# Item 0's experts, layer norm and channel statistics moved forward on VectorE, with idle products in TensorE's waits

**Trace summary.** How to read it: one execution, slowest core, us unless ns; L and a number is a source line. 1 busy time by engine, 2 the same in 40 slices (tenths; PEclk the granted TensorE clock), 3 DMA queues, 4 the chain that set the end, 5 groups by cost and what they waited for, 6 DMA issues and landing times.

```text
span 199.7 us, 2879 instructions
## 1 busy us (share of the span) xinstructions
PE 153.1 (77%) x866; PEld 95.4 (48%) x872; DVE 142.5 (71%) x708; ACT 81.8 (41%) x178; POOL 57.8 (29%) x100
## 2 busy tenths in 40 slices
PE   7889789898987979692875369301288999999893
PEld 2268569797775737431323135300263476454340
DVE  1663897992099991599997949999888358563571
ACT  4373558100541989528993038211100340633200
POOL 8692100283035720110541263506612102000000
PEclk9987999999999999997599859955575799999999
DMA  6940000000000000000000000000000000008911
GB/s 188 393 183 0 3 0 0 2 3 0 0 2 3 3 0 3 0 2 0 0 5 0 0 0 2 0 0 2 0 0 3 0 0 2 0 12 175 210 35 53
DMA packets 2403, 6.40 MB, mean 32 GB/s; under 512 B 193, under 2 KB 961, under 8 KB 2130
## 3 DMA queue, kind: packets, MB, share of 16 engines
q1 hardware_dynamic: 2240, 6.03, 10.3%
q10 hardware_dynamic: 146, 0.17, 0.5%
HBM read 5.91 MB, written 0.29 MB: 31 GB/s over the span
## 4 chain that ended last, share of the span: by engine, by line
PE 43%; DVE 29%; ACT 14%; POOL 5%; issue 5%; DMA 2%; POOLq 0%; DVEq 0%; ACTq 0%
PE ps L1203 38%; ACT arena L1077 10%; DVE simr L786 3%; DVE candr L803 2%; DVE arena L644 2%; PE ps L1302 2%; POOL gn_sh L344 2%; DVE conv_sb L790 2%; DVE wprod L660 2%; DVE xl L484 2%; DMA x_sb<-x 2%; PE ps L1213 2%; DVE conv_sb L781 2%; DVE bst L473 1%; DVE arena L800 1%
## 5 line engine op out<-in xcount | busy, mean ns | idle before, releaser
L1203 PE MATMUL ps<-idle_work 128*128 128x512 bf16 (+1 forms) x70 | 23.7, 469 | 6.3 <-DVE veps L478 3.5
L1203 PE MATMUL ps<-arena,w_first 128*32 128x256 f32 (+1 forms) x200 | 19.5, 371 | 6.4 <-ACT arena L1077 5.9
L373 POOL TENSOR_TENSOR wprod<-wprod 128x256 f32<-128x256 f32 x20 | 14.2, 729 | 29.8 <-DVE wprod L660 29.8
L1077 ACT ACTIVATE arena<-qrep,kcol 128x256 f32<-128x256 f32 x50 | 20.3, 494 | 0.2
L367 POOL TENSOR_TENSOR rstd<-veps,neg_half 128x2 f32<-128x2 f32 x10 | 7.1, 709 | 43.6 <-DVE veps L478 43.6
L660 DVE TENSOR_TENSOR wprod<-ps,win_w 128x640 f32<-128x640 f32 x20 | 15.5, 817 | 5.7 <-ACT win_w L1008 5.7
L1203 PEld LDWEIGHTS ps<-arena,w_first 128*32 128x32 f32 (+1 forms) x200 | 13.2, 142 | 11.4 <-ACT arena L1077 7.4
L1203 PEld LDWEIGHTS ps<-idle_work 128*128 128x128 bf16 x76 | 8.1, 117 | 17.5 <-issue 8.6
L1203 PE MATMUL ps<-xlT,w_moe 128*128 128x512 f32 x36 | 16.1, 597 | 0.0
L1203 PE MATMUL ps<-w_first,wprod 128*128 128x128 f32 x100 | 13.0, 277 | 0.4 <-POOL wprod L373 0.4
L398 POOL TENSOR_TENSOR arena<-conv_sb 128x64 f32<-128x64 f32 (+5 forms) x28 | 7.2, 296 | 19.1 <-DVE conv_sb L790 19.1
(11 more groups left out here) (241 smaller groups left out, 328.4 us busy)
## 6 DMA issues: line engine op xcount, KB each, us to landing
arena<-gate_dram SPq DMA_DIRECT2D x4, 512.0 KB, 7.9
w_moe<-pack_moe SPq DMA_DIRECT2D x1, 1728.0 KB, 10.4
w_peer<-pack_peer SPq DMA_DIRECT2D x1, 1057.5 KB, 6.7
w_conv<-pack_conv SPq DMA_DIRECT2D x1, 280.0 KB, 3.9
x_sb<-x SPq DMA_DIRECT2D x1, 256.0 KB, 3.6
out<-x1T SPq DMA_DIRECT2D x1, 256.0 KB, 2.1
w_mid<-pack_mid SPq DMA_DIRECT2D x1, 232.0 KB, 3.9
w_first<-pack_first ACTq DMA_DIRECT2D x1, 167.0 KB, 3.1
```

The lines of the kernel that those rows point to most:

```text
L373: nc.gpsimd.tensor_tensor(w[:, 0:2], w[:, 0:2], w[:, 2:4], ALU.add).then_inc(s["wsum_ready"], 1)
L1077: last = nc.scalar.activation(htan[:, b % 2, j, :], qrep[:, batchcols(n)], ACT.Tanh, bias=kcol[:, g:g + 1])
L1203: return nc.tensor.matmul(out, lhsT, rhs, start=start, stop=stop)
```

**Old kernel.**

| | us |
|---|---|
| median of 3 runs | 203.57 (202.52 to 205.77) |
| the profiled execution | 201.38 |
| its span in the trace | 199.7 |
| VectorE busy | 142.5 (71% of the span) |
| TensorE busy, products | 153.1 (77%) |
| ScalarE busy | 81.8 (41%) |
| GpSimd busy | 57.8 (29%) |
| the chain that ended last | 43% TensorE, 29% VectorE, 14% ScalarE, 5% GpSimd |

**Reference program.**

```python
t = t + _L2_ffn_ref(_ln_t(t), ...)       # product-key experts
t = t + _L3_attn_ref(_ln_t(t), ...)      # non-local attention

def _L2_ffn_ref(...):
    ...
    scores, pk_idx = jax.lax.top_k(all_scores, TOPK)
    ...
    h = jax.nn.gelu(h, approximate=False)
    h = jax.nn.softmax(scores, axis=-1) * h
    return jnp.einsum('bnhk,bnhkd->bnd', h, w_up)

def _ln_t(v, eps=1e-05):
    m = jnp.mean(v, axis=-1, keepdims=True)
    s = jnp.var(v, axis=-1, keepdims=True)
    return (v - m) / jnp.sqrt(s + eps)

def _L3_attn_ref(x, gamma, beta, ...):
    mean = jnp.mean(x, axis=(0, 1))
    var = jnp.mean((x - mean) ** 2, axis=(0, 1))
    feat = jax.nn.relu(gamma * (x - mean) * jax.lax.rsqrt(var + EPS) + beta)
    ...
```

**Change tried.** On VectorE, item 0's experts' sum, statistics, power request and normed tiles go ahead of the fourth tile's end, in two halves per item; item 0's hidden products go ahead of the third tile's largest sums; the channel statistics are taken by item; the bias takes one operation, with a negated mean made before it. On TensorE, the product of the attention's constant row (cbrow) goes ahead of all of this, the experts' products of item 0 stand behind the second tile, the experts' outputs lie in two banks, and idle products stand at other places.

```diff
@@ -260,7 +260,7 @@
         WSIM_BANKS = (6, 7)
         T1_BANK, T2_BANK = (5, 2), (6, 2)
         PWT_BANKS = (6, 1)
-        EXPERT_BANK = 7
+        EXPERT_BANKS = (7, 5)
 
         NORMS = [(0, 0), (0, 1), (1, 0), (2, 0), (1, 1), (2, 1), (3, 0), (3, 1), (4, 0), (4, 1)]
 
@@ -845,15 +845,39 @@
             inverse_sum(1)
             lists(2)
             lists(3)
+            hidden(0)
+            hidden(1)
             largest_sums(2)
-            hidden(0)
             strike(2)
             inverse_sum(2)
+
+            def after_experts(n):
+                some = slice(n * TPB, (n + 1) * TPB)
+                dve.wait_ge(s["peer_psum"], (n + 1) * TPB)
+                link(nc.vector.tensor_tensor(t_b[:, some], bank(EXPERT_BANKS[n])[:, 0:TOK].rearrange("q (t c) -> q t c", c=C),
+                                             t_a[:, some], ALU.add))
+                for t_ in HALVES[n]:
+                    last = nc.vector.bn_stats(bst[:, t_, :], t_b[:, t_, :])
+                link(last)
+
+            def means(n):
+                for t_ in HALVES[n]:
+                    last = nc.vector.bn_aggr(mv[:, t_, :], bst[:, t_, :])
+                return last
+
+            def variances(n):
+                some = slice(n * TPB, (n + 1) * TPB)
+                n_norm[0] += 1
+                nc.vector.tensor_scalar_add(veps[:, some], mv[:, some, 1], 1e-5).then_inc(s["ln_eps"], 1)
+                return n_norm[0]
+
             t = TILES - 1
             largest_sums(t)
-            hidden(1)
+            after_experts(0)
+            means(0)
             inverse_sum(t)
             strike(t)
+            item0 = variances(0)
             dve.wait_ge(s["candq_ready"], TILES)
             dve.wait_ge(s["norm_last"], 1)
             dve.wait_ge(s["pwT_psum"], t - 1)
@@ -863,24 +887,34 @@
                                                 cexp[:, t % 2].rearrange("q h k -> q (h k)"), ALU.is_equal, ALU.mult))
             nc.vector.tensor_reduce(pw_sum[:], pw[:, t % 2].rearrange("q h k -> q k h"), AX.X, ALU.add).then_inc(s["pw_last"], 1)
             hidden(2)
+            norm_apply(item0, t_b[:], HALVES[0][0:1])
             hidden(3)
-            dve.wait_ge(s["peer_psum"], TILES)
-            link(nc.vector.tensor_tensor(t_b[:], tiles4(bank(EXPERT_BANK)), t_a[:], ALU.add))
-
-            layer_norm(t_b[:], 1e-5)
-            dve.wait_ge(s["ln_tile"], norm_tiles(3, 1) + TPB)
-
-            nc.vector.tensor_tensor(t_b[:], t_b[:], xl[:, :, 0:C], ALU.add)
-            for n in range(NB):
+            norm_apply(item0, t_b[:], HALVES[0][1:2])
+            after_experts(1)
+            link(means(1))
+            item1 = variances(1)
+
+            def channel_stats(n):
                 dve.wait_ge(s["ln_T"], norm_tiles(3, n) + TPB)
-                last = nc.vector.bn_stats(bst[:, n, :], bank((4, 3)[n])[:, batchcols(n)])
-            link(last)
+                return nc.vector.bn_stats(bst[:, n, :], bank((4, 3)[n])[:, batchcols(n)])
+
+            def normed_added(n):
+                dve.wait_ge(s["ln_tile"], norm_tiles(3, n) + TPB)
+                some = slice(n * TPB, (n + 1) * TPB)
+                nc.vector.tensor_tensor(t_b[:, some], t_b[:, some], xl[:, some, 0:C], ALU.add)
+
+            channel_stats(0)
+            norm_apply(item1, t_b[:], HALVES[1])
+            normed_added(0)
+            link(channel_stats(1))
             link(nc.vector.bn_aggr(mv[:, 0, :], bst[:, 0:NB, :].rearrange("q n w -> q (n w)")))
             nc.vector.tensor_scalar_add(veps[:, 0:1], mv[:, 0, 1:2], 1e-5).then_inc(s["bn_eps"], 1)
+            nc.vector.tensor_scalar(nmax[:, 0:1], mv[:, 0, 0:1], -1.0, None, ALU.mult)
             dve.wait_ge(s["bn_rstd"], 1)
             link(nc.vector.tensor_tensor(bscale[:], rstd[:, 0:1], wt("first", "gamma3"), ALU.mult))
-            link(nc.vector.tensor_tensor(bbias[:], mv[:, 0, 0:1], bscale[:], ALU.mult))
-            nc.vector.tensor_tensor(bbias[:], wt("first", "beta3"), bbias[:], ALU.subtract).then_inc(s["bn_ready"], 1)
+            nc.vector.scalar_tensor_tensor(bbias[:], nmax[:, 0:1], bscale[:], wt("first", "beta3"), ALU.mult, ALU.add)\
+                .then_inc(s["bn_ready"], 1)
+            normed_added(1)
             for n in range(NB):
                 dve.wait_ge(s["ph_psum"], n + 1)
                 nc.vector.tensor_scalar(phT[:, n * TOK:(n + 1) * TOK], bank((1, 7)[n])[0:CI, 0:TOK],
@@ -1506,31 +1540,37 @@
 
             def experts(t):
                 pe.wait_ge(s["hw_ready"], t + 1)
-                mm(bank(EXPERT_BANK)[:, tokcols(t)], hw[:, tokcols(t)], wt("peer", "up")[0:NC_, :]).then_inc(s["peer_psum"], 1)
+                mm(bank(EXPERT_BANKS[t // TPB])[:, t % TPB * P:(t % TPB + 1) * P], hw[:, tokcols(t)], wt("peer", "up")[0:NC_, :]).then_inc(s["peer_psum"], 1)
 
             pe.wait_ge(s["value_weights_ready"], 1)
+            mm(tiles4(bank(2)), ones_row[:], cbrow[:].unsqueeze(1).to_broadcast([1, TILES, C]), True, False)
             for t in range(TILES):
-                if t >= 2:
-                    pe.wait_ge(s["hw_ready"], t - 1)
                 out = bank(PWT_BANKS[t % 2])[0:NC_, tokcols(t)]
 
                 if t < TILES - 1:
+                    if t == 2:
+                        pe.wait_ge(s["candq_ready"], 3)
+                        stay_busy(8, 0)
                     pe.wait_ge(s["pw_ready"], t + 1)
                     for h in range(PH_HEADS):
                         last = mm(out, pw[:, t % 2, h, :], ident, h == 0, h == PH_HEADS - 1)
                 else:
+                    stay_busy(2, 0)
+                    pe.wait_ge(s["candq_ready"], TILES)
+                    stay_busy(3, 0)
                     pe.wait_ge(s["pw_last"], 1)
                     last = nc.tensor.transpose(out, pw_sum[:], ident)
                 last.then_inc(s["pwT_psum"], 1)
-                if t >= 1:
-                    experts(t - 1)
-            experts(TILES - 1)
-
-            mm(tiles4(bank(2)), ones_row[:], cbrow[:].unsqueeze(1).to_broadcast([1, TILES, C]), True, False)
-            stay_busy(4, 4)
+                if t == 1:
+                    experts(0)
+                    experts(1)
+            experts(2)
+            experts(3)
+
             transposed(3, 0, bank(4))
+            stay_busy(6, 0)
             transposed(3, 1, bank(3)[:, TOK:])
-            stay_busy(8, 0)
+            stay_busy(6, 0)
             for n in range(NB):
                 some = batchcols(n)
                 pe.wait_ge(s["feat_ready"], n + 1)
```

**After the run.** Run time went down by 1.2%.

| | before | after |
|---|---|---|
| median of the timed runs, us | 203.83 (202.52 to 205.77) | 200.42 (199.53 to 200.56) |
| profiled execution, us | 201.38 | 200.48 |
| its span, us | 199.7 | 198.7 |

The ratio is 0.9879, 95% interval 0.9833 to 0.9924: faster, by 1.2%, which is less than 2%. On 203.83 us that is 2.5 us, 1.5 to 3.4.

What follows compares the result with a forecast made beforehand. The bound was VectorE's chain of waits around the fourth product-key tile, up to handing ScalarE the channel bias; 0.8 us added ahead and 2.0 us removed behind net about 1.2 us off 203.57, giving 202.3 us, range 200.7 to 203.9.

Steps and rivals of the forecast that it cites:

- What the change costs ahead of the experts' last product: Work added on VectorE before the experts' last product, around the fourth product-key tile: some 0.8 us in all.
- The hidden products of item 0: Ahead of the experts' last product: item 0's second-tile hidden product (0.27 us) moves from a wait into the path, costing about 0.2 us.
- Item 0's work in the wait for the exponential: Ahead of the fourth inverse sum: half the add, statistics and aggregations, about 1.2 us into roughly 0.9 us, 0.4 us late.
- The epsilon add: On VectorE, ahead of the experts' last product: costs 0.15 us more.
- What it saves behind it: Work removed from VectorE's path behind the experts' last product: together 2.0 us saved.
- From the add to item 1's norm: Behind the experts' last product: 3.44 us becomes about 2.2 us with item 0 done, 1.2 us saved.
- from that norm to the request for the channel's power: Behind item 1's norm: half the residual add and one channel statistic leave the path, about 0.6 us saved.
- the shorter bias: The channel bias VectorE hands to ScalarE, at the path's end: 0.2 us saved.
- The two norm tiles of item 0: Behind the experts' product: item 0's two norm tiles fit into VectorE's waits for TensorE.
- two transposes a little: On TensorE: idle products may hold the clock up and shorten two transposes a little; left out of the sum.
- The net: Whole kernel: savings less costs, about 1.2 us off 203.57, giving 202.3 us.
- The way to a slower time: Clock falls; six idle products at half speed precede item 1's transposes and first feature products, about 1 us each: 204.4 us.

**Why the prediction was right, and where its sizes were off.**

The main cause of the 1.2% is that item 0's experts' sum, statistics and power no longer stand on VectorE behind the experts' last product. With that work put back there, and idle products placed so that TensorE's clock stayed at 1.00 until item 1's norm, the time from the end of the fourth tile's lists to the first feature activation (the stretch, below) rose from 20.23 to 21.59 us, against 21.70 us before the change. In the traces the idle products that the change puts into TensorE's waits, ahead of the third and the fourth tile's transposes, are its partner: with these 13 left out, VectorE's new order saved 0.72 us of the stretch in place of 1.47; alone, in VectorE's old order, they saved 0.08. The timed runs do not show that they are needed: the median was 200.51 us without them and 200.36 us for the changed kernel timed beside it, and the trace without them is of one execution, of 204.43 us.

- **What the change costs ahead of the experts' last product.** Forecast 0.8 us, measured 0.4: from the end of the lists to the add that takes the experts' output 14.99 us in place of 14.58. This is the term of the sum that was furthest off. The hidden products of item 0, now ahead of the third tile's largest sums, were to cost 0.2 us and cost 0.3 (from the end of the lists to the fourth tile's eight maxima 8.34 us, before 8.01). Item 0's work in the wait for the exponential was to make the fourth inverse sum 0.4 us late; it came out 0.18 late (1.05 us from the maxima to the inverse sum, before 0.87). The epsilon add, forecast at 0.15 us, shows no cost of its own: inverse sum to the next product of VectorE took 1.96 us before and 1.93 after. From there to the add it is 2.68 us in place of 2.75.
- **What it saves behind it.** Forecast 2.0 us, measured 1.9 (from the add to the end of the bias 7.08 us before, 5.20 after). From the add to item 1's norm the forecast was 2.2 us in place of 3.44, and the trace shows 2.24; from that norm to the request for the channel's power 1.73 us in place of 2.28, so 0.55 (forecast 0.6); the shorter bias, with the power before it, 0.13 (forecast 0.2). The two norm tiles of item 0 did fit the waits for TensorE.
- **The clock.** The prediction left the idle products out as shortening "two transposes a little". That step was put too small, by the one trace without the 13 in the waits: the stretch is 0.75 us longer there than in the changed kernel. Of this, 0.41 us lie ahead of the add, as the fourth tile's transpose (0.41 us in place of 0.29) and the experts' products (1.24 us in place of 0.93) ran at a clock of 0.50, and 0.34 us behind it, as the six idle products between the two items' transposes were still running when item 1's norm was ready. The forecast had taken the experts' products at the pace they had before, when the clock was 1.00 between 148 and 150 us, without saying why that pace should hold in the new order. That it held in the changed kernel was luck as far as the forecast goes.
- **Behind the activation.** The first feature product starts 0.61 us behind the first feature activation in place of 0.80, which the sum did not have. Before, eight idle products at a clock of 0.50 stood ahead of it and ran to 157.27 us, past the activation at 156.40. In the changed kernel there are six, at 1.00, over at 155.06 us, ahead of the activation at 155.78. It is the idle products that hold the feature product back and not its own clock: where item 0's work was put back and six idle products ended ahead of the activation, it started 0.62 us behind it at a clock of 0.50.
- **The net.** Forecast 1.2 us; the traces show 1.47 in the stretch and 0.19 behind it, 1.7 us, and the ratio 0.9879 is 2.5 us (1.5 to 3.4). The direction, and that it is under 2%, were right. The size was low: 0.4 us as the cost ahead was less than forecast and 0.2 us at the feature product, less 0.1 us on the saving. On the forecast's base of 203.57 us the ratio gives 201.1 us, within the range; the median itself, 200.42 us, lies 0.3 us under the foot of the range, 200.7. What the timings show beyond the 1.7 us of the traces has no shown cause.
- **The way to a slower time** was that the clock falls and idle products at half speed stand before item 1's transposes and before the feature products, about 1 us each. In the changed kernel it did not happen. In the trace without the idle products in the waits the first half of it did, for 0.41 us ahead of the add and 0.34 us at the transposes, and that kernel was still faster than before, at a ratio of 0.9866 (0.9812 to 0.9921). The price at the feature products was seen as well: with item 0's work put back and eight idle products ahead of them at half clock they began 1.33 us behind the activation.

Beside the clock's part: eight idle products took 3.62 us (0.45 each) at a clock of 0.50 in the kernel before, and six took 1.46 us (0.24 each) at 1.00 in the changed kernel. The Trainium skill, TensorE: Matmul & The Clock Gate, section "What's actually happening", says that the array runs at either 1.2 or 2.4 GHz. The Trainium skill, TensorE: Matmul & The Clock Gate, section "Wait — 56ns, not 53.3ns?", gives about 427 and 216 ns from start to start for 512 columns. The traces come near to both, 0.02 to 0.03 us a product above them.

**What to carry to other kernels.**

When the last stage's sums are per item, move the first item's share into the waits of the stage before: what counts is only what stands behind the last product, and here 0.87 us between two steps of VectorE became 1.05 us with all of item 0's statistics in it. Place idle products so that they are over before the next real product is ready even at half clock, or see to it that the clock is up when they start. Judge such a pair of edits by trying each alone, and by timed runs as well as by a trace: in single traces they gave 0.72 and 0.08 us apart and 1.47 together, while the timed ratios were 0.9866 and 0.9965 apart and 0.9845 together, the first and the last not told apart by their intervals.

**What the runs showed of the hardware that was not expected.**

- The clock can fall right behind the stretch that one has tuned. With item 0's work put back behind the experts' last product and eight idle products ahead of the transposes, it was 1.00 to 156 us in the profiled execution and 0.50 from 157 us on, and the eight products that read the features then took 3.68 us; in the changed kernel the same eight took 1.94 us at 1.00.
- The same instructions far ahead of the change ran at another clock from one execution to the next: eight products of the first convolution took 1.42 us in one trace of the kernel before and 2.04 us in another, at a granted clock of 0.73 and 0.50 between 13 and 15 us. In the changed kernel they took 2.05 us (0.50), and 1.13 us (0.82) where its item 0 work was put back.
- An idle product costs nothing only while nothing waits behind it: ahead of item 1's transposes, six at half clock (five in the trace, 2.34 us) left VectorE idle for 0.44 us, and six at full clock (1.46 us) did not.
